# A six-stage transformer pass on one core: loads and turns reordered, denominator sums in PSUM, two attention units projected together

## What was changed

Stage a: the mask and the turned input come ahead of the keys. Loads: the three small loads of stage b come after `a_wo`; `x_wo` is loaded in two halves, of which the second comes after `x_kcq`. Unit 1: VectorE's four sums are kept in a PSUM bank, and unit 2's maxima are spread over 15 steps in place of 16. Units 0 and 1: the first unit's sum and context are multiplied by `w_old`, laid out along a row by four matmuls, and added to the second's, so one set of column sums and one projection is left; both joins of GpSimd's sums move to unit 2, step 2. In unit 2 GpSimd adds tiles up to 43 in place of 37. Several semaphores are merged.

```diff
-DEN_ACC_BANK = 5
+DEN_ACC_BANK = (None, 0, 5)
+MAX_STEPS = (7, 15)
-JOIN_STEP, JOIN_TILE = 2, 44
-DEN_STEPS, OUT_STEPS = (5, 7), (11, 13)
+JOIN_STEP, JOIN_TILE = 2, 45
+ROW_STEP, DEN_STEP, OUT_STEP = 1, 7, 11
...
-    return (t in (12, 13, 15), t in (5, 12, 19, 26), t % 3 != 1 or t > 38)[u]
+    return (t in (12, 13, 15), t in (5, 12, 19, 26), t % 3 != 1 or t > 43)[u]
...
-            load("b", dt_row[:, :], dram["dt"].partition_broadcast(P))
-            load("b", columns, dram["columns"])
-            load("b", temp, dram["temp"].partition_broadcast(P))
             for part, at_t in enumerate(ROPE_TILES):
...
                     load("awo", a_wo[:, :, :], dram["a_wo"])
+                    load("b", dt_row[:, :], dram["dt"].partition_broadcast(P))
+                    load("b", columns, dram["columns"])
+                    load("b", temp, dram["temp"].partition_broadcast(P))
...
-            load("wo", x_wo[:, :, :], dram["x_wo"])
+            load("wo", x_wo[:, 0:GH, :], dram["x_wo"][:, 0:GH, :])
             load("wq", x_wq[:, :, :], dram["x_wq"])
             load("kcq", x_kcq[:, :, :], dram["x_kcq"])
+            load("wo_late", x_wo[:, GH:X_H, :], dram["x_wo"][:, GH:X_H, :])
...
-                acc = bank(DEN_ACC_BANK, GQ) if u == 2 else den_dve[u][:, :]
+                acc = bank(DEN_ACC_BANK[u], GQ) if u else den_dve[0][:, :]
...
+            def join_units():
+
+                row = bank(ROW_BANK, GQ)
+                dve.wait_ge(ev("den_joined"), 2)
+                dve.wait_ge(ev("w_row"), 1)
+                link(dve, dve.tensor_tensor(den_dve[0][:, :], row, den_dve[0][:, :], ALU.mult))
+                dve.tensor_tensor(den_dve[1][:, :], den_dve[1][:, :], den_dve[0][:, :], ALU.add).then_inc(
+                    ev("den_joined"), 1)
+                dve.wait_ge(ev("ctx_un"), 1)
+                link(dve, dve.tensor_tensor(ctx_un[:, 0, :], row, ctx_un[:, 0, :], ALU.mult))
+                dve.wait_ge(ev("weighted"), UNIT_BASE[2])
+                dve.tensor_tensor(ctx_un[:, 1, :], bank(ACC_BANK[1], GQ), ctx_un[:, 0, :], ALU.add).then_inc(
+                    ev("ctx_joined"), 1)
...
-                    if u and k == JOIN_STEP:
-                        join_sums(u - 1)
...
-                    if u == 2 and k == OUT_STEPS[0] + 1:
-                        add_output(0, True)
...
+                    if u == 2 and k == JOIN_STEP:
+                        join_sums(0)
+                        join_sums(1)
+                    if u == 2 and k == JOIN_STEP:
+                        join_units()
...
             keep_warm(W["start"], 7)
+            loaded(pe, "cst")
+            mask_scores("a")
+            turn_x("a", nrm, "a")
             loaded(pe, "awkv")
...
-            loaded(pe, "cst")
-            turn_x("a", nrm, "a")
-            mask_scores("a")
             loaded(pe, "awq")
...
-                    if u == 2 and k in DEN_STEPS:
-                        v = DEN_STEPS.index(k)
-                        pe.wait_ge(ev("den_joined"), v + 1)
-                        sum_columns(v).then_inc(ev("den_cols"), 1)
-                    if u == 2 and k in OUT_STEPS:
-                        output(OUT_STEPS.index(k))
+                    if u == 2 and k == ROW_STEP:
+                        pe.wait_ge(ev("w_old"), 1)
+                        for j in range(QT):
+                            ins = pe.matmul(bank(ROW_BANK, P, j * P), w_old[:, j:j + 1].broadcast_to([P, P]), ident,
+                                            start=True, stop=True)
+                        ins.then_inc(ev("w_row"), 1)
+                    if u == 2 and k == DEN_STEP:
+                        pe.wait_ge(ev("den_joined"), 3)
+                        sum_columns(1).then_inc(ev("den_cols"), 1)
+                    if u == 2 and k == OUT_STEP:
+                        output(1)
```

More of the change, by code:

```diff
@@ L125 @@
 SHIFT_BANK = 5
+ROW_BANK = 7
 DEN_BANK = (6, 6, 1)
-DEN_ACC_BANK = 5
+DEN_ACC_BANK = (None, 0, 5)
 MAX_ROW_BANK = (4, 7, 7)
 MAX_EARLY = 2
+MAX_STEPS = (7, 15)
 OUT_BANK = (((7, 0), (7, 1), (4, 0), (4, 1)),) * 2 + (((6, 0), (7, 0), (2, 0), (3, 0)),)
@@ L146, in maxes_at @@
     early = 0 if u else MAX_EARLY
-    steps, total = (UNIT_TILES[u] + 1) // 2 - 1, MAX_BASE[u + 2] - MAX_BASE[u + 1] - early
+    steps, total = MAX_STEPS[u], MAX_BASE[u + 2] - MAX_BASE[u + 1] - early
     return range(early + total * k // steps, early + total * (k + 1) // steps) if k < steps else range(0)
 def summed_on_dve(u, t):
-    return (t in (12, 13, 15), t in (5, 12, 19, 26), t % 3 != 1 or t > 38)[u]
+    return (t in (12, 13, 15), t in (5, 12, 19, 26), t % 3 != 1 or t > 43)[u]
 def sums_done(u, t):
@@ L174 @@
 NORMS = ("a", "b", "c", "d", "e", "f")
+ATTENTIONS = ("a", "e")
 def variances(t):
@@ L187 @@
 LOADS = dict(x=1, cst=1, cst_late=1, awkv=2, awq=1, awo=1, b=3, bw=2, cgu_first=1, lora=3, cgu=1, cdown=1, ctx0=1, ctx1=1,
-             rope0=1, rope1=1, wr=2, wo=2, wo_twice=2, wq=1, kcq=1, small=3, ew=2, fgu=2, fgu_late=1, fdown=6)
+             rope0=1, rope1=1, wr=2, wo=2, wo_late=1, wo_twice=2, wq=1, kcq=1, small=3, ew=2, fgu=2, fgu_late=1, fdown=6)
 GU_EARLY = 5
@@ L271, in build @@
         w_old = at("w_old", R9 + 2440, [P, QT])
-        d_den = at("d_den", R9 + 2448, [P, QT])
         d_inv = at("d_inv", R9 + 2456, [P, UNITS, QT])
@@ L673, in _ @@
                         queries_high(1)
[L674 to L677, removed]
+                    if u == 1 and t == 3:
+                        act.wait_ge(ev("weighted"), UNIT_BASE[1])
+                        act.activation(ctx_un[:, 0, :], bank(ACC_BANK[0], GQ), ACT.Copy).then_inc(ev("ctx_un"), 1)
+                    if u == 1 and t == 3:
                         act.wait_ge(ev("w_diff"), 1)
@@ L686, in _ @@
             for j in (0, 2):
-                act.wait_ge(ev("d_out"), (UNITS - 1) * QT + j + 1)
+                act.wait_ge(ev("d_out"), QT + j + 1)
                 b, at_b = OUT_BANK[UNITS - 1][j]
@@ L789, in turned_twice @@
             def turned_twice(t, b=0):
-                dve.wait_ge(ev(t + "_xT_psum"), 1)
+                dve.wait_ge(ev("xT_psum"), 1 + NORMS.index(t))
                 src = bank(b, 2 * S).rearrange("p (c s) -> p c s", c=DC).unsqueeze(2)
@@ L819, in value_blocks @@
                 dve.tensor_tensor(vbd[:, :].rearrange(split, e=2, d=hd), v.rearrange(split, e=2, d=hd), par,
-                                  ALU.mult).then_inc(ev(t + "_vbd"), 1)
+                                  ALU.mult).then_inc(ev("att_vbd"), 1)
             def softmax(t):
@@ L843, in softmax @@
                 link(dve, dve.reciprocal(row_inv[:, 0:nh], row_sum[:, 0:nh]))
-                dve.wait_ge(ev(t + "_o_psum"), 1)
+                dve.wait_ge(ev("att_o_psum"), ATTENTIONS.index(t) + 1)
                 dve.tensor_tensor(oT[:, :].rearrange("p (h d) -> p h d", h=nh),
@@ L847, in softmax @@
                                   row_inv[:, 0:nh].unsqueeze(2).broadcast_to([P, nh, hd]),
-                                  ALU.mult).then_inc(ev(t + "_o"), 1)
-                dve.wait_ge(ev(t + "_oT_psum"), 1)
-                dve.tensor_copy(oT[:, :], bank(1, P)).then_inc(ev(t + "_oT"), 1)
+                                  ALU.mult).then_inc(ev("att_o"), 1)
+                dve.wait_ge(ev("att_oT_psum"), ATTENTIONS.index(t) + 1)
+                dve.tensor_copy(oT[:, :], bank(1, P)).then_inc(ev("att_oT"), 1)
             def add_columns(b):
@@ L890, in _ @@
             norm_b()
-            dve.wait_ge(ev("b_xT_psum"), 1)
+            dve.wait_ge(ev("xT_psum"), 1 + NORMS.index("b"))
             for c in range(DC):
@@ L1035, in sum_probs @@
                 done, n = sums_done(u, t)
-                acc = bank(DEN_ACC_BANK, GQ) if u == 2 else den_dve[u][:, :]
+                acc = bank(DEN_ACC_BANK[u], GQ) if u else den_dve[0][:, :]
                 dve.wait_ge(ev("probs"), UNIT_BASE[u] + t + 1)
                 if not any(summed_on_dve(u, w) for w in range(t)):
+                    if u == 1:
+                        dve.wait_ge(ev("ctx_un"), 1)
                     dve.tensor_copy(acc, probs[:, (UNIT_BASE[u] + t) % PROBS, :]).then_inc(ev(done), 1)
@@ L1076, in shift, with add_output @@
                     ev("q_shift"), 1)
-            def add_output(u, first=False):
+            def join_units():
[5 more added lines that the diff above has]
+                    ev("den_joined"), 1)
+                dve.wait_ge(ev("ctx_un"), 1)
+                link(dve, dve.tensor_tensor(ctx_un[:, 0, :], row, ctx_un[:, 0, :], ALU.mult))
+                dve.wait_ge(ev("weighted"), UNIT_BASE[2])
+                dve.tensor_tensor(ctx_un[:, 1, :], bank(ACC_BANK[1], GQ), ctx_un[:, 0, :], ALU.add).then_inc(
+                    ev("ctx_joined"), 1)
+            def add_output(u):
                 for j in range(QT):
-                    dve.wait_ge(ev("d_out"), u * QT + (j | 1) + 1)
+                    dve.wait_ge(ev("d_out"), (j | 1) + 1)
                     b, at_b = OUT_BANK[u][j]
```

(54 more changed lines are left out.)

## The computation

```python
x = x + L0_xattn(layernorm(x), ctx)   # stage a: 16 heads; causal mask leaves 64 keys
x = x + L0_attn(layernorm(x))         # stage b: gated projection, softmax(-dt) weights
x = x + L0_ffn(layernorm(x))          # stage c: 8 experts, low-rank parts, router
x = x + L1_xattn(layernorm(x), ctx)   # stage d: 16 heads x 64 queries, 6272 keys, rope
x = x + L1_attn(layernorm(x))         # stage e: 32 heads, causal, self-attention
x = x + L1_ffn(layernorm(x))          # stage f: 32 experts, top 8

# stage d, per head:
scores = q_r @ k_r.T ; attn = softmax(scores) ; ctx_c = attn @ kv_r
out    = concat_heads(ctx_c @ w_kc_kv.T) @ Wo.T
```

## The kernel as it stood

| | us |
|---|---|
| time, median of 3 runs | 265.24 |
| profiled execution: its own time | 265.12 |
| profiled execution: its span | 263.3 |
| TensorE busy | 244.6 (93% of the span) |
| VectorE busy | 176.6 (67%) |
| ScalarE busy | 103.1 (39%) |
| GpSimd busy | 83.7 (32%) |

### Profiler output for the unedited kernel

How to read it: one execution, slowest core, us unless ns; L and a number is a source line. 1 busy time by engine, 2 the same in 40 slices (tenths; PEclk the granted TensorE clock), 3 DMA queues, 4 the chain that set the end, 5 groups by cost and what they waited for, 6 DMA issues and landing times.

```text
span 263.3 us, 3827 instructions
## 1 busy us (share of the span) xinstructions
PE 244.6 (93%) x1421; PEld 141.1 (54%) x1421; DVE 176.6 (67%) x373; ACT 103.1 (39%) x194; POOL 83.7 (32%) x76
## 2 busy tenths in 40 slices
PE   6999999979978999998999897999999998889994
PEld 2446944668866475554566453355454545454452
DVE  1268876738799868898687784635675475685532
ACT  2024264565861344343335340735336542031310
POOL 1041000000002986548597877334315200000000
PEclk9999999999999999999999999999999999999999
DMA  6999999930050000079993000000000007100000
GB/s 176 357 422 416 407 423 435 429 108 0 2 136 23 2 1 0 0 275 423 273 221 76 2 0 0 0 1 2 0 1 0 2 0 264 64 2 0 2 0 11
DMA packets 8290, 32.65 MB, mean 124 GB/s; under 512 B 1232, under 2 KB 2960, under 8 KB 6864
## 3 DMA queue, kind: packets, MB, share of 16 engines
q1 hardware_dynamic: 8048, 32.24, 34.3%
q10 hardware_dynamic: 224, 0.16, 0.2%
HBM read 31.29 MB, written 0.07 MB: 119 GB/s over the span
## 4 chain that ended last, share of the span: by engine, by line
PE 57%; DVE 18%; DMA 12%; SPq 9%; issue 2%; ACT 1%; POOL 0%; DVEq 0%
PE ps L1548 17%; DMA x_kcq<-x_kcq 12%; DVE key_max L1030 10%; SPq L381 9%; PE ps L1534 7%; PE ps L1516 7%; PE ps L1540 6%; PE ps L1690 4%; PE ps L1708 2%; PE ps L1570 2%; PE ps L1484 2%; PE ps L1389 1%; DVE den_dve L1047 1%; PE ps L1457 1%; DVE ps L1047 1%
## 5 line engine op out<-in xcount | busy, mean ns | idle before, releaser
L667 ACT ACTIVATE probs<-ps 128x512 f32<-128x512 f32 x98 | 53.4, 600 | 76.2 <-PE ps L1540 74.7
L489 POOL TENSOR_TENSOR den_pool<-den_pool,probs 128x512 f32<-128x512 f32 x52 | 67.4, 1297 | 42.0 <-ACT probs L667 37.5
L1030 DVE TENSOR_REDUCE key_max<-ps 128x1 f32<-128x484 f32 (+3 forms) x104 | 61.9, 652 | 14.1 <-PE ps L1516 13.6
L1548 PE MATMUL ps<-probs,kv 128*64 128x512 f32 x196 | 48.1, 604 | 0.0
L1516 PE MATMUL ps<-keys,q_hh 128*128 128x484 f32 (+3 forms) x104 | 39.7, 423 | 3.7 <-DVE key_max L1030 3.3
L1534 PE MATMUL ps<-q_hh,keys 128*128 128x512 f32 x98 | 40.1, 414 | 0.2 <-ACT probs L667 0.2
L1540 PE MATMUL ps<-q_lm,keys 66*128 66x512 f32 x98 | 38.5, 396 | 0.0
L1047 DVE TENSOR_TENSOR ps<-ps,probs 128x512 f32<-128x512 f32 x34 | 23.8, 700 | 19.8 <-ACT probs L667 17.8
L1516 PEld LDWEIGHTS ps<-keys,q_hh 128*128 128x128 f32 x104 | 18.9, 189 | 20.1 <-DVE key_max L1030 17.3
L1534 PEld LDWEIGHTS ps<-q_hh,keys 128*128 128x128 f32 x98 | 18.4, 189 | 16.6 <-issue 10.5
L457 POOL TENSOR_TENSOR vec<-vec 64x1 f32<-64x1 f32 (+1 forms) x6 | 3.4, 569 | 68.8 <-DVE vec L718 47.9
(11 more groups left out here) (254 smaller groups left out, 299.4 us busy)
## 6 DMA issues: line engine op xcount, KB each, us to landing
l_gu<-c_gu SPq DMA_DIRECT2D x2, 2048.0 KB, 19.7
l_gu<-f_gu SPq DMA_DIRECT2D x1, 3072.0 KB, 12.5
l_gu<-f_gu SPq DMA_DIRECT2D x1, 2112.0 KB, 7.6
l_down<-c_down SPq DMA_DIRECT2D x1, 2048.0 KB, 26.4
x_wo<-x_wo SPq DMA_DIRECT2D x1, 2048.0 KB, 26.8
x_wq<-x_wq SPq DMA_DIRECT2D x1, 2048.0 KB, 29.2
x_kcq<-x_kcq SPq DMA_DIRECT2D x1, 1536.0 KB, 31.4
l_down<-f_down SPq DMA_DIRECT2D x2, 768.0 KB, 17.7
```

The costliest lines, as they stand in the source:

```text
L489: pool.tensor_tensor(acc, acc, probs[:, (UNIT_BASE[u] + t) % PROBS, :], ALU.add).then_inc(ev(done), 1)
L667: act.activation(probs[:, n % PROBS, :], bank(SCORE_BANK[n % 3], GQ), ACT.Exp).then_inc(ev("probs"), 1)
L1030: dve.tensor_reduce(key_max[:, UNIT_GROUP[u], j, k:k + 1], bank(MAX_BANK[n % 3], b - a), AX, ALU.max).then_inc(ev("key_max"), 1)
L1548: pe.matmul(bank(ACC_BANK[u], GQ, rows=slice((t % 2) * L, (t % 2) * L + L)), kv[:, UNIT_FIRST[u] + t, 0:L], probs[:, (UNIT_BASE[u] + t) % ...
```

## Measured

The edit saved 3.5% of the run time.

The changed kernel takes 256.19 us (median of 4, 254.67 to 257.34) against 265.44 us (median of 4): 9.25 us less, a ratio of 0.9654 with a 95% interval of 0.9586 to 0.9722. The four times fall in two pairs, 254.67 and 255.28 us with a mean granted TensorE clock of 1.000, and 257.09 and 257.34 us with 0.987; the profiled execution is the 257.34 one.

What follows compares the result with a forecast made beforehand. It took loads and TensorE's waits to bound the start, TensorE and VectorE unit 1, TensorE unit 2. Savings of 2.0, 4.0 and 1.9 us sum to 7.9 (257.3 us); with some lost between stages, 258.0 us, range 255.3 to 262.5.

Steps and rivals of the forecast that it cites:

- The sum: Whole kernel: the gains predicted for its three stretches, 7.9 us in all, or 257.3 us before losses where stages meet.
- the start: Kernel start: filling TensorE's wait for the context and landing `x_kcq` about 2.4 us sooner saves 2.0 of 2.7 us.
- unit 1: Unit 1: moved join, sums in PSUM and maxima complete a step sooner together save 4.0 us, TensorE taking some back.
- The step that failed: Unit 1, VectorE: 1.4 us for the join and about 0.7 us for each of three adds, 3.5 us.
- Unit 2: Unit 2, TensorE's chain: column sums (0.79 us) and a projection (1.88 us) go, four matmuls (0.8 us) come; 1.9 us saved.
- The way to the other side: Unit 2, step 2: six joining operations, near 6 us, stall ScalarE and TensorE; start's gain lost; 266.5 us; no separate chance.

## Afterwards

### Why the prediction was right, and where its reasons were not

The time, 256.19 us, lies within the range, and the forecast of 258.0 us was 1.8 us high. The sum, 7.9 us, meets the 7.80 us between the two profiles in part by luck: the start was put too high by 0.6 us, unit 1 too low by 0.6, and within unit 1 the parts were priced the wrong way round.

**Main cause: the maxima in 15 steps in place of 16, in unit 1, which is 4.61 of the 7.80 us.** While unit 1 runs, TensorE and VectorE find the 52 maxima of unit 2. Before, they were spread over 16 of 17 steps of two tiles, and the unit ended on VectorE: the chain shows a sum of 1.42 us, four maxima in 2.21 us and the shift's small operations (which turn the maxima into what the next unit subtracts), and only then TensorE's last ten products, 8.95 us after the start of its last weighing of four tiles. With the maxima in 15 steps it is 6.20 us and all of it is TensorE. This spread as the only change to the kernel before brings unit 1 from 48.73 to 44.39 us; all parts together bring it to 44.12. The reading is steady: in the five profiles of kernels with all or nearly all of the change that keep the 15 steps, unit 1 took 44.10 to 44.12 us. The time of the whole kernel shows it less sharply: with the spread alone the ratio was 0.9887, with an interval of 0.9773 to 1.0001.

Fewer steps do not make the maxima sparser. By the kernel's own formula, with steps counted from 0, 16 steps hold three maxima each but for steps 3, 7, 11 and 15, which hold four; 15 steps hold three or four, with four in every even step from 2 on, where TensorE also begins with a weighing of four tiles (1.87 us on the chain). Before, each of the three VectorE operations on the chain, the join and two of the sums, stood directly ahead of one of the four-maxima steps without a weighing. And the last sum, which stood ahead of the last four maxima, now comes behind them (maxima from 151.25 us, sum at 154.09). The order at the end is read from the traces; that the place of the four-maxima steps is what shortens the middle is worked out from the kernel and was not tested by itself.

**The step that failed: 3.5 us for the join and for sums in PSUM.** The change takes the join of unit 0's sums out of unit 1 and keeps VectorE's sums there in PSUM. The prediction read 1.41, 1.40 and 1.42 us of VectorE on the chain and took them as the price of those operations, leaving about 1 us to the maxima; it also counted three adds where only two stood on the chain, the third having taken 0.92 us off it. With the sums put back in SBUF the adds took 0.92 to 1.76 us in place of 0.69, and unit 1 took 44.10 us; with the join of unit 0's sums put back into unit 1, 44.11 us. Once the maxima are in 15 steps neither costs anything alone, and both together 0.27 us at most (44.39 against 44.12). They were on the chain because of what stood right behind them. They do count without the spread: with 16 steps and both parts kept, unit 1 took 46.01 us, 2.72 less than before; the middle of the unit is as short as in the changed kernel (37.88 us, against 39.78 before) and the end is long (8.13 us). The two remedies overlap in the middle; only the spread cures the end.

The Trainium skill, "SBUF — State Buffer", section "Who interferes with whom", says that a VectorE instruction with two inputs in SBUF contends with a GpSimd instruction that reads SBUF. The trace agrees: the add of 128x512 took 0.92, 1.17 and 1.76 us with its sum in SBUF while GpSimd was adding too, and 0.69 us with the sum in PSUM while GpSimd was adding, or with the sum in SBUF while GpSimd was idle. It is a true cost of VectorE that was not on the path.

**The start: 2.0 us predicted, 1.41 in the profiled pair, 4.55 in an execution that kept the full clock.** The prediction had turning and masking fill the wait for the context, and the second half of `x_wo`, moved behind `x_kcq`, let that load land about 2.4 us sooner. Both waits went as foreseen. The cause was half right. With TensorE's old order put back the kernel was as fast (ratio 0.9616 to the kernel before, against 0.9654), so no gain of turning first can be seen in the time. With the loads put back the ratio was 0.9797, at a slightly lower mean clock; `x_kcq` then lands at 57.3 us in place of 53.8, and stage d can't begin the projection that uses it before. What the load allows is not always used. In the profiled execution stage c began 3.50 us sooner than before (its router logits at 31.12 us in place of 34.62) and its last gate products were only 0.22 us sooner (42.30 in place of 42.52), because TensorE ran at half clock in between (0.50 to 0.51 from 32 to 38 us). This execution is one of the two at 257 us; those whose mean clock was 1.000 took 255.

**Unit 2: 1.9 us predicted, 1.72 measured.** One projection, 1.88 us, and one set of column sums, 0.79 us, went; the four matmuls that lay `w_old` along a row cost 0.89 us against an estimate of 0.8.

**The way to the other side didn't come about.** The fear was that six joining operations in one piece would hold up VectorE's sums, and by them ScalarE and TensorE. They took VectorE from 161.71 to 165.78 us, 4.1 us and not 6; two sums that had waited followed by 167.2 us, and then VectorE waited 0.78 us for ScalarE again. TensorE was busy for 42.00 of the 42 us from 163 to 205 us, so the piece did not reach it.

### What to carry to other kernels

An operation on the chain shows that its engine was late there, not that its length is the loss: before making it cheaper, see whether the work right behind it can be moved, and undo each part alone, since two cures of one wait don't add. Where one stage prepares for the next, let the preparation end a step early, so that its last reductions, and any other work queued ahead of them, don't stand between the stages. When a start gets faster, list the loads by landing time: a load that used to be early can become the floor.

### What the runs showed of the hardware

TensorE's granted clock is the chance part of this kernel. Three stretches of the changed kernel's profile (us, TensorE busy, weight loads, VectorE, ScalarE, GpSimd; granted clock; DMA share; GB/s):

```profile
28.00:30.00 2.00, 1.97 (x27) 1.83 (x25) 1.22 (x5) 0.59 (x1) 0.64 (x2) 1.00 1.09 426
30.00:32.00 2.00, 1.73 (x8) 1.19 (x8) 1.54 (x3) 0.59 (x1) 0.00 (x0) 0.78 0.99 407
32.00:34.00 2.00, 2.00 (x7) 0.75 (x9) 1.31 (x7) 1.79 (x4) 0.00 (x0) 0.50 1.06 442
```

and of the run with the sums in SBUF, which went through the same stage sooner:

```profile
28.00:30.00 2.00, 1.70 (x19) 1.29 (x16) 0.88 (x4) 1.18 (x2) 0.64 (x2) 1.00 1.08 417
30.00:32.00 2.00, 2.00 (x12) 1.01 (x12) 1.73 (x8) 1.06 (x2) 0.00 (x0) 1.00 0.98 411
32.00:34.00 2.00, 2.00 (x26) 0.99 (x24) 1.83 (x9) 1.97 (x4) 0.00 (x0) 1.00 1.11 463
```

0.50 is the lower of the two levels, 1.2 GHz. The first eight gate products took 3.68 us there and 1.94 us at full clock. In both executions TensorE had waited for loads 10 to 15 us earlier (1.1 and 0.7 us in the one, 0.4 us in the other) and paused 0.30 us for the layer norm just before, and only the first lost the clock. The kernel with the maxima back in 16 steps lost it in the same place (0.51 from 30 to 32 us) without any wait of TensorE for a load before. What decides it stays open. A second thing stays open: the mask's matmuls at 4 to 9 us took 2.07 or 2.08 us in some executions and 1.12 to 1.20 in others, in the old order and in the new, while the profiles of the kernel before and of the changed one both show a granted clock of 1.00 for the first 16 us.
